# A recommendation tower rewritten tile by tile: ten tables picked by matmul, sixteen gathered

## What was changed

The whole program is written anew for single tiles of 128 samples, without loops. Ten tables are picked, over stretches of 512 samples that begin at different tiles (`PHASE`), and sixteen are gathered; the last two picked tables are gathered for the first three tiles. A pick is made in two halves of four chunks, with a mask of 4 x 512 each, made from int32 ids against the row number. The transposed rows and the picked ones are now copied into `feat` by ScalarE; VectorE transposes the interactions straight out of PSUM, and ScalarE takes the pairs. Each tile's 128 interactions are one block on TensorE, and the layers work on 128 columns. The ring of gathered groups holds seven groups of up to four rows. All ids of the gathered rows are loaded at the start. A table's load is split in two (112 and 13 rows of 4 KB).

```diff
-SELECTED = [0, 7, 8, 10, 14, 17, 18]
...
-RING = 3
...
+PICKED = [0, 7, 8, 10, 14, 17, 18, 19, 22, 23]
+PHASE = [0, 0, 0, 1, 1, 2, 2, 2, 3, 3]
+WT = 4
+LATE = 3
+NE = sum(p < LATE for p in PHASE)
...
+N = WT * P
+
+STAGES = 3
+HALVES = 3
+IDS = 4
+RING = 7
 BANKS = 2
...
+def tile_groups(t):
+
+    groups = [(a, a + 4) for a in range(S0, F, 4)]
+    return groups + ([(1 + NE, S0)] if t < LATE else [])
...
+def windows():
+
+
+    found = []
+    for t in range(NT):
+        for o in range(NS):
+            if t == 0 and PHASE[o] in (1, 2):
+                found.append((o, 0, 0, PHASE[o] * P))
+            elif t % WT == PHASE[o]:
+                found.append((o, t, PHASE[o] * P if t + WT > NT else 0, N))
+    return found
...
+            def fetch_group(n):
+                t, a, b = GROUPS[n]
+                if n >= RING:
+                    pool.wait_ge(turned, n - RING + 1)
+                for s in range(a, b):
+                    at = FIRST_GATHER[n] + s - a
+                    pool.indirect_dma_start(rows[:, n % RING, s - a, :], None, tables[SLOTS[s] - 1],
+                                            bass.IndirectOffsetOnAxis(ap=idx[:, at:at + 1], axis=0))\
+                        .then_inc(rows_in[n % RING], 16)
...
+            def pick(w):
+                o, _, c0, c1 = WINDOWS[w]
+                if w >= 1:
+                    pe.wait_ge(kept, w)
+                pe.wait_ge(high_done, o + 1)
+                pe.wait_ge(low_done, o + 1)
+                for h in range(2):
+                    pe.wait_ge(onehot_done, 2 * w + h + 1)
+                    for c in range(HC):
+                        at = h * HC + c
+                        for q in range(PARTS):
+                            m = pe.matmul(pick_ps[:, c0:c1], parts[:, o, q, at * D:(at + 1) * D],
+                                          onehot[:, (2 * w + h) % HALVES, c, c0:c1],
+                                          start=(at == 0 and q == 0),
+                                          stop=(at == CHUNKS - 1 and q == PARTS - 1))
+                    m.then_inc(picked, 1)
+
+            def gram_tile(t):
+                pe.wait_ge(placed, FIRST_GROUP[t + 1])
+                pe.wait_ge(staged_placed, t + 1)
+                if t >= 1:
+                    pe.wait_ge(z_done, t)
+                for j in range(SUB):
                     for s in range(QUADS):
...
+            def layer1(t):
+                pe.wait_ge(zt_done, t + 1)
+                if t >= 1:
+                    pe.wait_ge(second_taken, t)
+                for n in range(C1):
+                    to = mlp_ps[:, n // 2, n % 2 * P:(n % 2 + 1) * P]
+                    for c in range(ZC):
+                        pe.matmul(to, w1z[:, c, n * P:(n + 1) * P], zt[:, c, :], start=(c == 0), stop=False)
+                    at = t % WT * P
+                    pe.matmul(to, w1d[:, n * P:(n + 1) * P], dense[:, t // WT % 2, at:at + P],
+                              start=False, stop=True).then_inc(hidden, 1)
...
+            for t in range(NT - 1):
+                groups = list(range(FIRST_GROUP[t + 1], FIRST_GROUP[t + 2]))
+                ws = list(range(FIRST_WINDOW[t + 1], FIRST_WINDOW[t + 2]))
+                gram_tile(t)
+                turn_rows(groups[0])
+                pick(ws[0])
+                turn_rows(groups[1])
+                turn_pairs(t)
+                for w in ws[1:-1]:
+                    pick(w)
...
+                layer1(t)
+                turn_rows(groups[2])
+                pick(ws[-1])
+                for n in groups[3:]:
+                    turn_rows(n)
...
+                layer2(t)
...
+            for o in range(NE):
+                cut_leading(o)
+                make_low(o)
+                make_onehot(2 * o)
+                make_onehot(2 * o + 1)
...
+            for t in range(NT):
+                make_z(t)
+                ahead = min(2 * FIRST_WINDOW[t + 2] + HALVES, 2 * NW) if t + 2 <= NT else 2 * NW
+                for k in range(done, ahead):
+                    make_onehot(k)
...
+                score(t)
...
+            def place_staged(t):
+                slots = NE if t < LATE else NS
+                at = t % WT * P
+                if t % WT == 0:
+                    act.wait_ge(dense_in[t // WT % 2], 16 * (t // WT // 2 + 1))
+                act.activation(features(t)[:, :, 0], dense[:, t // WT % 2, at:at + P], ACT.Copy)
+                act.wait_ge(kept, FIRST_WINDOW[t + 1])
+                act.activation(features(t)[:, :, 1:1 + slots].rearrange("d p s -> d s p"),
+                               staged[:, 0:slots, at:at + P], ACT.Copy).then_inc(staged_placed, 1)
...
+            for t in range(NT - 1):
+                groups = list(range(FIRST_GROUP[t + 1], FIRST_GROUP[t + 2]))
+                ws = list(range(FIRST_WINDOW[t + 1], FIRST_WINDOW[t + 2]))
+                place_rows(groups[0])
+                take_pairs(t)
+                keep_pick(ws[0])
+                place_rows(groups[1])
+                take_zt(t)
+                for w in ws[1:-1]:
+                    keep_pick(w)
...
+                keep_hidden(t)
+                place_rows(groups[2])
+                keep_pick(ws[-1])
+                place_staged(t + 1)
+                for n in groups[3:]:
+                    place_rows(n)
```

More of the change, by code:

```diff
@@ L30 @@
 D = 128
+B = 2048
+NT = B // P
 TABLE_ROWS = [1000, 1250, 12500, 1250, 125000, 1250, 12500, 1000, 1000, 1250, 1000, 12500, 1250,
               12500, 1000, 1250, 12500, 1000, 1000, 1000, 12500, 1250, 1000, 1000, 1250, 1000]
-SELECTED = [0, 7, 8, 10, 14, 17, 18]
-FETCHED = [f for f in range(len(TABLE_ROWS)) if f not in SELECTED]
-SLOTS = [0] + [1 + f for f in SELECTED] + [1 + f for f in FETCHED]
-LATE = SELECTED[5:]
+PICKED = [0, 7, 8, 10, 14, 17, 18, 19, 22, 23]
+PHASE = [0, 0, 0, 1, 1, 2, 2, 2, 3, 3]
+FETCHED = [f for f in range(len(TABLE_ROWS)) if f not in PICKED]
+SLOTS = [0] + [1 + f for f in PICKED] + [1 + f for f in FETCHED]
 F = len(SLOTS)
+NS = len(PICKED)
+S0 = 1 + NS
+WT = 4
+LATE = 3
+NE = sum(p < LATE for p in PHASE)
 K_MAX = (F - 1) // 2
@@ L45, with window_samples @@
 CHUNKS = 8
+HC = CHUNKS // 2
 CR = ROWS // CHUNKS
+CR_EVEN = CR // 16 * 16
 PARTS = 2
 LEADING = 0xFFFFF000
-STAGES = 4
-RING = 3
[L51 to L66, removed]
-BANKS = 2
[L70 to L88, removed]
+ROW = CHUNKS * D
+N = WT * P
[3 more added lines that the diff above has]
+RING = 7
+BANKS = 2
+FW = P * F + SUB
+def tile_groups(t):
+    groups = [(a, a + 4) for a in range(S0, F, 4)]
+    return groups + ([(1 + NE, S0)] if t < LATE else [])
+GROUPS = [(t, a, b) for t in range(NT) for a, b in tile_groups(t)]
+FIRST_GROUP = [sum(len(tile_groups(i)) for i in range(t)) for t in range(NT + 1)]
+ROWS_LANDED = [16 * sum(GROUPS[m][2] - GROUPS[m][1] for m in range(n % RING, n + 1, RING))
+               for n in range(len(GROUPS))]
+FIRST_GATHER = [sum(b - a for _, a, b in GROUPS[:n]) for n in range(len(GROUPS) + 1)]
+def windows():
[7 more added lines that the diff above has]
+    return found
+WINDOWS = windows()
+NW = len(WINDOWS)
+FIRST_WINDOW = [sum(w[1] < t for w in WINDOWS) for t in range(NT + 2)]
+def window_samples(w):
+    o, t, c0, c1 = WINDOWS[w]
+    last = min(t + (WT if t or not PHASE[o] else PHASE[o]), NT)
+    at = [0] * N
+    for i in range(t, last):
+        at[i % WT * P:(i % WT + 1) * P] = range(i * P, (i + 1) * P)
+    return at
 def pair_rows():
@@ L104, in pair_rows, with tower @@
     return rows
-def tower(nc, dense_t, ids_fetched, ids_selected, tables, w1_pairs, w1_dense, w2, w3, b1, b2, out):
-    B = dense_t.shape[1]
+def tower(nc, dense_t, ids_fetched, ids_windows, tables, w1_pairs, w1_dense, w2, w3, b1, b2, out):
     H1 = w1_dense.shape[2]
@@ L150, in tower @@
[L150 to L153, removed]
-        h2 = sb("h2", [P, 2, H2], F32)
[L155 to L162, removed]
@@ L176, in tower @@
-        staged_in = sem("staged_in")
-        zt_in = sem("zt_in")
+        ids_b = sb("ids_b", [P, IDS, N], I32)
+        onehot = sb("onehot", [CR, HALVES, HC, N], F32R)
+        rows = sb("rows", [P, RING, 4, D], F32)
+        staged = sb("staged", [P, NS, N], F32)
+        dense = sb("dense", [P, 2, N], F32)
+        feat = sb("feat", [P, 2, FW], F32)
+        z = sb("z", [P, F + K_MAX, SUB], F32)
+        pairs = sb("pairs", [P, K_MAX, F], F32)
+        zt = sb("zt", [ZK, ZC, P], F32)
+        h1 = sb("h1", [P, C1, P], F32)
@@ new lines, in tower @@
+        h2 = sb("h2", [P, 2, H2], F32)
+        h2w = sb("h2w", [P, H2], F32)
+        y = sb("y", [P, NT], F32)
+        yt = sb("yt", [NT - 1, P], F32)
+        tables_s = [feat[0:CR, 1, k * ROW:(k + 1) * ROW] for k in range(STAGES)]
+        leading = [z[0:CR, :, :].rearrange("p g f -> p (g f)")[:, 0:ROW],
+                   staged[0:CR, NE:NE + 2, :].rearrange("p o n -> p (o n)")]
+        w1b = h1[:, :, :].rearrange("p c n -> p (c n)")
+        turn_ps = psum("turn_ps", [P, BANKS, 512])
+        gram_ps = psum("gram_ps", [P, SUB, SUB])
```

(225 more changed lines are left out.)

623 lines of the change are left out of this document (132 added, 491 removed).

## The computation

```python
e = jnp.stack([tbl_0[ids[:, 0]], tbl_1[ids[:, 1]], ..., tbl_25[ids[:, 25]]], axis=1)
combined = jnp.concatenate([dense_output[:, None, :], e], axis=1)   # 2048 x 27 x 128
interactions = jnp.einsum('bfd,bgd->bfg', combined, combined)
iu, ju = jnp.triu_indices(27, k=1)
z = jnp.concatenate([dense_output, interactions[:, iu, ju]], axis=1)
h = jnp.concatenate([z, r_dense_output], axis=1)
h = jnp.maximum(h @ W_top1 + b_top1, 0.0)    # 607 x 512
h = jnp.maximum(h @ W_top2 + b_top2, 0.0)    # 512 x 256
y = h @ W_top3                               # 256 x 1
```

## Baseline

| what | value |
|---|---|
| time, median of 3 runs (lowest to highest) | 435.27 us (434.85 to 439.22) |
| the profiled execution's own time, and its span | 435.37 us, 433.3 us |
| busy: TensorE / VectorE / ScalarE / GpSimd | 319.7 / 291.3 / 85.8 / 310.3 us |
| mean granted TensorE clock | 0.905 |
| the chain that ended last, share of the span | GpSimd 38%, DMA 21%, TensorE 17%, issue 15%, VectorE 4% |
| gathers of GpSimd into `rows` | 304, the first started at 2.8 us, the last at 408.1 us |

### One profiled run, no edit

The page is one execution under the profiler, slowest core; times in us unless marked ns, Lnnn a source line. Parts: engine busy times, 40 slices in busy tenths (PEclk is TensorE's granted clock), DMA queues, the critical chain, the costliest instruction groups (busy, mean ns, idle before and its releaser), DMA issues.

```text
span 433.3 us, 13352 instructions
## 1 busy us (share of the span) xinstructions
PE 319.7 (74%) x5733; PEld 281.6 (65%) x5733; DVE 291.3 (67%) x311; ACT 85.8 (20%) x168; POOL 310.3 (72%) x315
## 2 busy tenths in 40 slices
PE   0156668959849898598839899498849897777877
PEld 0055568858739777487739678387748786656776
DVE  3078849978836997379835997369935996464332
ACT  2025311212211122012211222012111222101131
POOL 6788857778777777777777777777777777777500
PEclk9998667998987999699987999699988999966989
DMA  4754526473273125512253224622173122122200
GB/s 107 118 172 154 151 63 185 127 116 84 61 108 90 43 67 82 116 49 61 67 105 82 54 55 82 118 54 59 51 111 93 53 62 67 53 56 51 61 3 2
DMA packets 24127, 35.68 MB, mean 82 GB/s; under 512 B 7858, under 2 KB 17690, under 8 KB 24100
## 3 DMA queue, kind: packets, MB, share of 16 engines
q0 software_dynamic: 9856, 20.20, 23.4%
q1 hardware_dynamic: 14244, 15.06, 12.5%
HBM read 35.24 MB, written 0.01 MB: 81 GB/s over the span
## 4 chain that ended last, share of the span: by engine, by line
POOL 38%; DMA 21%; PE 17%; issue 15%; DVE 4%; SPq 3%; POOLq 1%; ACT 0%; DVEq 0%; ACTq 0%
POOL rows L341 37%; DMA rows<-tbl,idx 10%; DMA ids_b<-ids_selected 6%; PE pick_ps L416 4%; DMA feat<-tbl 4%; PE turn_ps L379 3%; PE mlp_ps L429 3%; PE gram_ps L395 3%; SPq L244 2%; PE mlp_ps L448 2%; DMA idx<-ids_fetched 1%; DVE onehot L633 1%; POOL late_rows L341 1%; PE mlp_ps L431 1%; PE pick_ps L448 1%
## 5 line engine op out<-in xcount | busy, mean ns | idle before, releaser
L341 POOL DMA_INDIRECT rows<-tbl,idx x304 | 305.8, 1006 | 96.7 <-issue 89.6
L416 PE MATMUL pick_ps<-onehot,parts 125*128 125x256 f32 x864 | 127.5, 306 | 30.5 <-DVE onehot L633 20.8
L416 PEld LDWEIGHTS pick_ps<-onehot,parts 125*128 125x128 f32 x864 | 116.9, 211 | 36.6 <-issue 21.5
L667 DVE COPY feat<-turn_ps 128x512 f32<-128x512 f32 (+1 forms) x90 | 76.6, 873 | 94.5 <-PE turn_ps L379 94.2
L633 DVE TENSOR_TENSOR onehot<-ids_s,chunk_ps 125x2048 fp32r<-125x2048 f16 x54 | 122.2, 2274 | 0.7
L379 PE MATMUL turn_ps<-ident,rows 128*128 128x128 f32 x304 | 55.8, 304 | 65.7 <-DMA rows<-tbl,idx 60.1
L379 PEld LDWEIGHTS turn_ps<-ident,rows 128*128 128x128 f32 x304 | 39.1, 154 | 73.2 <-issue 49.9
L823 ACT ACTIVATE gram<-gram_ps 128x216 f32<-128x216 f32 x64 | 35.9, 562 | 138.2 <-PE gram_ps L395 138.1
L395 PEld LDWEIGHTS gram_ps<-feat 128*32 128x32 f32 x4096 | 47.5, 116 | 23.7 <-issue 18.7
L395 PE MATMUL gram_ps<-feat 128*32 128x27 f32 x4096 | 55.6, 200 | 8.7 <-issue 6.2
L429 PE MATMUL mlp_ps<-zt,w1z 117*128 117x256 f32 (+1 forms) x180 | 44.2, 384 | 5.6 <-DVE zt L685 4.9
(11 more groups left out here) (40 smaller groups left out, 123.9 us busy)
## 6 DMA issues: line engine op xcount, KB each, us to landing
ids_b<-ids_selected SPq DMA_DIRECT2D x8, 875.0 KB
rows<-tbl,idx POOLq DMA_INDIRECT x304, 2.5
feat<-tbl SPq DMA_DIRECT2D x7, 500.0 KB
staged<-dense_t SPq DMA_DIRECT2D x8, 128.0 KB
zt<-dense_t SPq DMA_DIRECT2D x8, 128.0 KB, 2.4
w1z<-w_pairs SPq DMA_DIRECT2D x3, 234.0 KB
w1ab<-w_dense SPq DMA_DIRECT2D x2, 256.0 KB
w2s<-w SPq DMA_DIRECT2D x2, 256.0 KB
```

Of the source, the lines that this page charges most:

```text
L341: pool.indirect_dma_start(to, None, tables[table], bass.IndirectOffsetOnAxis(ap=idx[:, u, n:n + 1], axis=0))\
L416: m = pe.matmul(pick_ps, parts[:, o, q, c * D:(c + 1) * D], onehot[:, o % RING, c, :], start=(c == 0 and q == 0), stop=(c == CHUNKS - 1 an ...
L667: dve.tensor_copy(feat[:, u, :, a:b].rearrange("d p s -> d s p"), turn_ps[:, turn_bank(u, g, first), 0:(b - a) * P] .rearrange("d (s p) -> ...
```

## Forecast, written ahead of the run

The prediction took the bound to move from GpSimd's gathers to TensorE: start about 62 us, 15 tiles of 22.3 us (335 us) and a tail of about 19 us sum to 416 us, range 394 to 441 us.

## Timing with the edit

The edit cost 6.0% of the run time.

The changed kernel takes 464.91 us (median of five runs, 459.27 to 467.36) against 435.27 us: a ratio of 1.0604, 95% interval 1.0514 to 1.0695. It is 6% slower.

A forecast was written before the change was run, and what follows sets the result against it.

The forecast's parts named there:

- a start of 62 us: Before the first tile's interactions: eight tables split and masked by VectorE one after another, about 62 us by the masks' time.
- fifteen tiles of 22.3 us: The middle: TensorE's work of about 21.5 us plus 0.8 us of waits per tile, 335 us for 15 tiles.
- a tail of 19 us: The end: the serial tail of the last tile, about 19 us.
- That GpSimd would be relieved and TensorE become the bound: Per tile: GpSimd's gathers, 262 instead of 308, need 20.8 us; TensorE's work, about 21.5 us, becomes the bound.
- TensorE's work of 21.5 us a tile: TensorE per tile: from 19.8 us, with larger picks, about 0.5 us less for transposes, perhaps 0.8 us more for layer 1.
- the picks at 9.0 us a tile: TensorE's picks: 2.5 of 512 columns at 3.6 us each per tile, 9.0 us where 7.6 stood.
- The waits in TensorE's order: Between last pick and next interactions: three ScalarE copies, partly covered by the last transposes and layer 2; 0.8 us per tile.
- way to the other side: Slow strided copies out of PSUM, TensorE's clock unchanged: 24.3 us a tile, 446 us; slower by over 1% had 0.18.

## Afterwards

### Why the prediction was wrong

The forecast was 416 us, faster; the kernel takes 464.9 us, slower. It was the sum of a start of 62 us, fifteen tiles of 22.3 us and a tail of 19 us. The trace has 52.4 us, fifteen tiles of 25.8 us and 25.9 us.

**That GpSimd would be relieved and TensorE become the bound: right.** GpSimd's busy time fell from 305.8 to 252.0 us, but it then waited 75.5 us for TensorE to free its buffers.

**TensorE's work of 21.5 us a tile: right in sum, in part by luck.** It was busy 150.1 us in a stretch of 6.98 tiles, 21.5 us each. But the forecast put the picks at 9.0 us a tile (2.5 of 3.6 us) in place of 7.6. A pick of 512 columns did take 3.66 us where the clock was at full speed; over the stretch, 73.9 us for 286 matmuls, 16 to a pick, are 4.13 us each, 10.3 us a tile, and the rows of the kernel before give 7.8 us (57.9 us for 26 picks of 256). The rest of TensorE's work came out that much smaller. With the wait gone and the clock at 0.99, TensorE's work was 20.6 us a tile.

**The waits in TensorE's order: this is the step that failed.** The forecast named them (the copies behind the last pick, covered only in part by the last transposes and layer 2) and gave them 0.8 us a tile. They took 4.3 us. Of that, 2.4 us is the wait for ScalarE before the interactions, 35.1 us in all; about 1.2 us is a pause inside them, 23.2 us in all, that the forecast did not have; the rest are waits and pauses in the layers. The forecast put no length on ScalarE's copy of the ten picked slots. It takes 2.77 us for 1280 columns written 108 bytes apart, and the copy of the last transposed rows, 1.2 us, stands behind it on the same engine. The forecast's own way to the other side had slow strided copies in it, those out of PSUM, and put a tile at 24.3 us; the tile was 25.8 us. VectorE took 1.12 us for 1024 columns, 128 bytes apart, in the kernel before (190 to 370 us):

```profile
L660 DVE COPY feat<-staged 128x1024 f32<-128x1024 f32 x8 | 9.0, 1125 | 0.0
```

**The main cause of the outcome is that copy.** With nothing changed but that all slots except the last pick's are copied earlier, the wait fell from 35.1 to 0.6 us and the kernel took 420.6 us, 3.2% faster than the kernel before instead of 6% slower, and near the 416 us forecast. That nearness is in part luck: its tiles take 22.8 us and its tail 25.6 us, both longer than forecast, and its start of 52.0 us is 10 us shorter. With the copy put back on VectorE, whole and still behind the pick, it took 426.3 us.

**The wait cost more than its length.** The same instructions kept TensorE busy 358.0 us with the wait and 348.9 us without it. Two more runs bear this out: with the interactions in two halves, where the wait stayed at 35.0 us, TensorE was busy 359.2 us; with the copy on VectorE it was busy 346.0 us. The granted clock from 190 to 370 us was 0.90 with the wait and the pauses inside the interactions, 0.93 with the wait and hardly a pause (4.1 us in all), and 0.98 with the pauses (24.4 us) and no wait. So it is the wait that lowers the clock most, and the pauses by themselves do little. In the changed kernel the pick that follows a tile's wait and interactions can run 5.6 us where a pick of the same size later in the tile takes 3.9 us. The granted clock of these two, one after the interactions and one later in the same tile (stretch, its length, busy us of TensorE, its weight loads, VectorE, ScalarE and GpSimd, then the clock as the first number without a count behind it):

```profile
291.90:297.40 5.50, 5.50 (x19) 4.33 (x18) 2.63 (x3) 1.77 (x2) 3.77 (x4) 0.67 0.17 39
305.90:309.70 3.80, 3.80 (x20) 3.08 (x18) 1.67 (x1) 1.57 (x3) 2.58 (x3) 1.00 0.14 36
```

The first has part of its time at the lower of the clock's two levels, 1.2 GHz; the second is all at 2.4 GHz. Ahead of the first TensorE had stood 2.42 us for ScalarE and 1.52 us inside the interactions.

**What the move of three tables cost, and what it is worth.** With seven tables picked and nineteen gathered in the new structure, ScalarE's copy still whole and behind the last pick (seven slots, 2.01 us), the kernel took 429.5 us; by the ratios (0.9875 against 1.0604) that is about 32 us less than with ten. Of the 35 us between the profiled executions the tiles account for 22 us (24.35 us each in place of 25.8) and the start for 13 us (the first interactions at 39.0 us in place of 52.4). TensorE's order with its waits set the pace there too: no gather stands in the chain between 190 and 370 us, while GpSimd, never held, needed 23.75 us a tile. Ten tables with the copy repaired took 420.6 us, about 9 us less than this; but no run has seven tables with the copy repaired, so it is not shown that ten are better. In the run with seven the last gather started at 387.6 us, and its rows were not transposed until about 400 us, so a repair there could gain some 10 us at most by this estimate, and the two might come out level.

**The pauses inside the interactions are real and were not worth their length.** With the interactions in two halves, a transpose group and half a pick between them, the pauses fell from 23.2 to 4.1 us and the time did not change measurably (459.4 us, a ratio of 1.0602 where it was 1.0604). There 10.1 of 19.1 us came back as waits for the pairs and the masks, which that order makes later. With the copy repaired too, it was 416.7 us against 420.6, and 12.9 of 15.7 us came back. What the pauses alone cost, with nothing else made later, stays open.

**Start and tail.** The start came 10 us earlier than forecast, the tail was 7 us longer: the last tile's own wait, pause and layers run in series, in part at the lower clock (a granted 0.75 from 405 us on). Why the start was shorter no run shows.

### What to carry to other kernels

Before work is moved onto an engine that is close behind the bound, follow its instruction order and put a measured length on every copy that stands between two of its blocks; one 2.8 us copy decided this case. Split such a copy so that only what the last producer made comes after it, or give it to an engine that has time and is quicker at its stride. When the old bound has slack again, see who it now waits for: GpSimd's wait for TensorE, 75.5 us, was the sign that the gain had gone into the new bound's holes.

### What the runs showed of the hardware that was not expected

ScalarE pays for a strided write: 1024 columns in a row took 1.06 us (the leading parts), 1024 columns written 108 bytes apart 2.25 us, and 1280 of them 2.77 us. Out of PSUM, 512 columns in a row took 0.60 us and 512 written 108 bytes apart 1.22 us:

```profile
L494 ACT ACTIVATE staged<-pick_ps 128x512 f32<-128x512 f32 x18 | 10.8, 597 | 43.3 <-PE pick_ps L319 43.3
```

VectorE copied the same 1280 in 1.45 us, 1.14 ns a column where ScalarE took 2.16. The Trainium skill, "SBUF — State Buffer", Door 1: The DMA port swizzle, says that SBUF has lines of 16 bytes and that each access which crosses to a new one pays a penalty; ScalarE's times agree. What VectorE pays for the stride is not shown, since no run has it copying as many columns in a row.

VectorE's copy slowed a gather that ran beside it: with VectorE copying 1280 columns, one gather took 1.89 us, the one before it 0.95 us, and one beside a mask made by VectorE 0.95 us again. From 190 to 370 us a gather took 0.99 us on average in the kernel before and 1.01 us with the copy put back on VectorE, and 0.94 us with ScalarE making the copies.

The pauses of TensorE inside the interactions, 0.8 to 1.9 us each, one in every tile, came where its instructions are shortest. They are tied to a place in the program: in the changed kernel and in those with the copy split or back on VectorE, whose TensorE program is the same, the pause falls after 195 matmuls of the first tile's interactions, 224 of the second's, 236 of the third's and 139 of the fourth's. In the kernel before, whose interactions stand in four blocks between other work inside loops, they were 6.2 us in all. One fell from 263.17 to 264.84 us; just ahead of it the instruction queue moved a packet:

```profile
q8 instruction: 1, 0.02, 5.9%
```

This row is of 262.0 to 263.2 us. That the pauses go when longer instructions stand between the halves points to instructions used up faster than they arrive; no run shows it outright. The Trainium skill, "Runtime: NRT & Kernel Launch", Instruction fetch mechanics, says that a sequencer fetches the next 16 KB while it executes and that the crossing is mostly hidden; if these pauses are such crossings, runs of short matmuls are an exception to it.
